# Two-hop block on one core: six token blocks sorted by expert in two chunks, two blocks dense

## The edit

`HEAD` rises from 5 to 6. The sorted blocks are ranked and scattered in two chunks: blocks 0 to 3, with routing steps in the sixth attention block, and blocks 4 and 5, in the eighth. The second chunk fills the room that the first left in each expert's last tile and then goes on in tiles behind; `NT` becomes 31 and `expert` is made from both chunks. The choice for block 6 is no longer interleaved with coefficients but run behind the last of them. Six dense items, not eight, stand ahead of the tiles, and ten, not sixteen, behind. The results of blocks 0 to 3 are loaded once 23 tiles are stored (`NT1`), those of blocks 4 and 5 after all 31; GpSimd adds blocks 0 to 2, and VectorE adds blocks 3 to 5 at its program's end. `CR` rises from 4 to 5.

```diff
-    CR = 4
+    CR = 5
...
-    HEAD = 5
-    GROUP = ((0, HEAD * TS), (HEAD * TS, HEAD * TS + TS), (HEAD * TS + TS, NK))
+    HEAD = 6
+    CH = 4
+    GROUP = ((0, CH * TS), (CH * TS, HEAD * TS), (HEAD * TS, HEAD * TS + TS), (HEAD * TS + TS, NK))
     NT = (2 * HEAD * ST + E * (TW - 1)) // TW
     STEPS_D = [(s, e) for s in range(HEAD, NS) for e in range(E)]
     ND = len(STEPS_D)
-    ITEMS = [("dense", j) for j in range(E)] + [("tile", t) for t in range(NT)] + [("dense", j) for j in range(E, ND)]
-    FIRST = E
+    NT1 = CH * ST * 2 // TW + E - 1
+    FIRST = 6
+    ITEMS = [("dense", j) for j in range(FIRST)] + [("tile", t) for t in range(NT)] + [("dense", j) for j in range(FIRST, ND)]
...
-                if t == XR:
-                    store_dense(HEAD)
             choice_v = choice_y[0:2 * N].rearrange("(v n t p) d -> n v p t d", v=2, t=TS, p=P)
-            for t in range(NT - YR, NT):
-                sp.wait_ge(y_out[t % YR], 16 * TP * (t // YR + 1))
-            for s in range(HEAD):
-                for v in range(2):
-                    sp.dma_start(yin[:, s, v], choice_v[s, v]).then_inc(yin_in[s], 16)
-            for s in range(HEAD):
+            for t1, s0, s1 in ((NT1, 0, CH), (NT, CH, HEAD)):
+                for t in range(t1 - YR, t1):
+                    sp.wait_ge(y_out[t % YR], 16 * TP * (t // YR + 1))
+                for s in range(s0, s1):
+                    for v in range(2):
+                        sp.dma_start(yin[s][:, v], choice_v[s, v]).then_inc(yin_in[s], 16)
+            store_dense(HEAD)
+            for s in range(HEAD // 2):
                 sp.wait_ge(out_added, s + 1)
                 sp.dma_start(out_v[s], x2[:, s * TS:s * TS + TS, :]).then_inc(out_done, 16)
-            for s in range(HEAD + 1, NS):
-                store_dense(s)
+            store_dense(HEAD + 1)
+            for s in range(HEAD // 2, HEAD):
+                sp.wait_ge(late_out, s - HEAD // 2 + 1)
+                sp.dma_start(out_v[s], x2[:, s * TS:s * TS + TS, :]).then_inc(out_done, 16)
...
+            half = CH * TS - 2
+            for n in range(CH * TS):
                 place_row(0, n)
-            second_ids()
-            for n in range(HEAD * TS):
+            second_ids(0)
+            for n in range(half):
+                place_row(1, n)
+            pool.wait_ge(slot_ready, 2)
+            for n in range(CH * TS, HEAD * TS):
+                place_row(0, n)
+            for n in range(half, CH * TS):
+                place_row(1, n)
+            second_ids(1)
+            for n in range(CH * TS, HEAD * TS):
                 place_row(1, n)
...
-            for s in range(HEAD):
+            for s in range(HEAD // 2):
                 part = slice(s * TS, s * TS + TS)
                 pool.wait_ge(yin_in[s], 32)
-                pool.tensor_tensor(yin[:, s, 0], yin[:, s, 0], yin[:, s, 1], ALU.add).then_inc(first_added, 1)
+                pool.tensor_tensor(yin[s][:, 0], yin[s][:, 0], yin[s][:, 1], ALU.add).then_inc(first_added, 1)
                 pool.wait_ge(first_added, s + 1)
-                pool.tensor_tensor(x2[:, part], x2[:, part], yin[:, s, 0], ALU.add).then_inc(out_added, 1)
+                pool.tensor_tensor(x2[:, part], x2[:, part], yin[s][:, 0], ALU.add).then_inc(out_added, 1)
...
+                    if p == 0 and s in (CH + 1, HEAD + 1):
+                        route_exp((s - CH - 1) // 2)
                     if p == 0 and not first:
                         post_a(s - 1, 1 - par)
-                    if p == 0 and s > HEAD:
-                        route_exp(s - HEAD - 1)
...
                         for j in range(EARLY):
                             gelu_dense(j)
                             high_dense(j)
+                        route_exp(2)
...
+                if r == 1:
+                    done = mark(dve.tensor_scalar(added, bank[:, 4, ST - E:ST], 1.0 / TW, 0.5 - 0.5 / TW, ALU.mult, ALU.add))
+                    yield
+                    dve.wait_ge(dve_step, done)
+                    done = mark(dve.tensor_scalar(added, added, ROUND, -ROUND, ALU.add, ALU.add))
+                    dve.tensor_scalar(room, tcount, float(TW), None, ALU.mult)
+                    yield
+                    dve.wait_ge(dve_step, done)
+                    done = mark(tt(added, added, tcount, ALU.subtract))
+                    yield
+                    dve.wait_ge(dve_step, done)
+                    done = mark(tt(tprod, earlier[:], added.unsqueeze(1).to_broadcast([P, E, E]), ALU.mult))
+                    yield
+                    dve.wait_ge(dve_step, done)
+                    done = mark(dve.tensor_reduce(ahead, tprod, AX_X, ALU.add))
+                    yield
+                    dve.wait_ge(dve_step, done)
+                    dve.scalar_tensor_tensor(tend2, ahead, tend[:, E - 1:E], added, ALU.add, ALU.add)
+                    dve.scalar_tensor_tensor(jump, ahead, tend[:, E - 1:E], tend, ALU.add, ALU.subtract)
+                    done = mark(tt(over, ranks, room.unsqueeze(1).to_broadcast([P, g, E]), ALU.is_ge))
+                    yield
+                    dve.wait_ge(dve_step, done)
+                    done = mark(tt(over, over, jump.unsqueeze(1).to_broadcast([P, g, E]), ALU.mult))
+                    yield
+                    dve.wait_ge(dve_step, done)
+                    done = mark(tt(over, over, tbase.unsqueeze(1).to_broadcast([P, g, E]), ALU.add))
+                    yield
+                    dve.wait_ge(dve_step, done)
+                    done = mark(dve.scalar_tensor_tensor(place[:, n0:n1, :], over, float(TW), ranks, ALU.mult, ALU.add))
...
+                if r == 0:
+                    return
...
+                done = mark(dve.scalar_tensor_tensor(tile_e, past[:, :, E - 1], -float(E), tile_e, ALU.mult, ALU.add))
+                yield
+                dve.wait_ge(dve_step, done)
+                done = mark(tt(tile_e, tile_e, tile_e2, ALU.add))
+                yield
+                dve.wait_ge(dve_step, done)
+                dve.tensor_scalar(expert[:], tile_e, float(E - 1), None, ALU.min).then_inc(expert_ready, 1)
...
-            routers = [route_b(r) for r in range(3)]
+            routers = [route_b(r) for r in range(4)]
...
-                    if s == HEAD + 1 and k == 0:
-                        route_a(0)
-                    if s == HEAD + 1 and (3 <= k < 10 or k >= 13):
+                    if s in (CH + 1, HEAD + 1) and k == 0:
+                        route_a((s - CH) // 2)
+                    if s == CH + 1 and (2 <= k < 15 or k >= 17):
                         next(routers[0], None)
-                    if last and k == 0:
-                        route_a(1)
-                    if last and k >= 5:
+                    if last and (2 <= k < 9 or 12 <= k < 18):
                         next(routers[1], None)
+                        if k != 2:
+                            next(routers[1], None)
+                    if last and k == NK - 1:
+                        route_a(2)
...
+            for _ in routers[2]:
+                pass
...
+                if EARLY <= i < FIRST:
+                    for _ in range(3):
+                        next(routers[1], None)
                 if i == CHOOSE:
-                    route_a(2)
+                    route_a(3)
                 if i > CHOOSE:
-                    next(routers[2], None)
+                    next(routers[3], None)
...
+            for s in range(HEAD // 2, HEAD):
+                part = slice(s * TS, s * TS + TS)
+                dve.wait_ge(yin_in[s], 32)
+                dve.tensor_tensor(x2[:, part], x2[:, part], yin[s][:, 0], ALU.add).then_inc(late_added, 1)
+                dve.wait_ge(late_added, s - HEAD // 2 + 1)
+                dve.tensor_tensor(x2[:, part], x2[:, part], yin[s][:, 1], ALU.add).then_inc(late_out, 1)
...
-            def rank():
-                n0, g = 0, HEAD * TS
+            def rank(r):
+                n0, n1 = GROUP[r]
                 pe.wait_ge(ranks_const, 1)
-                pe.wait_ge(sel_ready, 1)
-                flat = sel16[:, n0:g, :].rearrange("p n e -> p (n e)")
-                mm(bank[:, 4, 0:g * E], before16[:], flat, start=True, stop=False)
-                for n in range(g - 1):
-                    mm(bank[:, 4, (n + 1) * E:g * E].rearrange("p (n e) -> p n e", e=E), ones16[:],
-                       sel16[:, n0 + n, :].unsqueeze(1).to_broadcast([P, g - 1 - n, E]), start=False, stop=(n == g - 2))
-                for n in range(g):
-                    ins = mm(bank[:, 4, ST - E:ST], ones16[:], sel16[:, n0 + n, :], start=(n == 0), stop=(n == g - 1))
+                pe.wait_ge(sel_ready, r + 1)
+                mm(bank[:, 4, n0 * E:n1 * E], before16[:], sel16[:, n0:n1, :].rearrange("p n e -> p (n e)"),
+                   start=True, stop=False)
+                for n in range(n1 - 1):
+                    m0 = max(n + 1, n0)
+                    mm(bank[:, 4, m0 * E:n1 * E].rearrange("p (n e) -> p n e", e=E), ones16[:],
```

(102 more changed lines are left out.)

## What the kernel has to compute

```python
def gat(inlayer, inlayer2, adj_mat, W, b, w1, b1, w2, b2):
    h = inlayer2 @ W.T + b
    logits = (h @ w1 + b1)[:, None] + (h @ w2 + b2)[None, :]
    bias_mat = -1e9 * (1.0 - (adj_mat > 0))
    return softmax(leaky_relu(logits, 0.01) + bias_mat, axis=-1) @ inlayer

def ffn(x, gate_w, gate_b, W1, b1, W2, b2):
    probs = softmax(x @ gate_w + gate_b)
    top2_vals, top2_idx = top_k(probs, 2)      # cw: these at their places, else 0
    for e in range(8):
        out += cw[:, e:e + 1] * (gelu(x @ W1[e] + b1[e]) @ W2[e] + b2[e])
    return out

x = x + gat(layernorm(x), ...)
x = x + ffn(layernorm(x), ...)
```

## Baseline

| quantity | value |
|---|---|
| time, median of 3 (lowest to highest) | 465.38 us (464.0 to 466.45) |
| profiled execution: time, span in the profile | 465.41 us, 463.2 us |
| PE / DVE / ACT / POOL busy | 419.6 / 368.6 / 192.8 / 172.6 us |
| attention matmuls (L1255) | 512, from 48.5 to about 312 us |
| scatter to `sorted_x` (L500) | 40 indirect DMAs, 1145 ns each |
| scatter to `choice_y` (L515) | 54 indirect DMAs, 1121 ns each |
| dense items / tiles | 24 / 27 |
| GpSimd's additions to `x2` (L541, L543) | 5 of 1264 ns and 5 of 2139 ns |

### Its profile

How to read it: one execution, slowest core, us unless ns; L and a number is a source line. 1 busy time by engine, 2 the same in 40 slices (tenths; PEclk the granted TensorE clock), 3 DMA queues, 4 the chain that set the end, 5 groups by cost and what they waited for, 6 DMA issues and landing times.

```text
span 463.2 us, 6953 instructions
## 1 busy us (share of the span) xinstructions
PE 419.6 (91%) x2306; PEld 227.0 (49%) x2306; DVE 368.6 (80%) x837; ACT 192.8 (42%) x327; POOL 172.6 (37%) x212
## 2 busy tenths in 40 slices
PE   2699999999988999999997899999588899999995
PEld 2593344434423544445443345446366666656553
DVE  0347787999999999999999898965547877757786
ACT  0719941131421121121230223267566766677752
POOL 8920601102003002020000177687004777777491
PEclk9958999999999999999999999999889999999999
DMA  5999999999952999989700011111501333211552
GB/s 181 208 107 105 105 106 138 207 159 172 105 52 19 117 160 188 128 73 104 76 0 1 6 47 49 35 47 49 147 0 59 93 97 99 72 46 46 166 151 78
DMA packets 45428, 43.97 MB, mean 95 GB/s; under 512 B 4449, under 2 KB 41585, under 8 KB 45138
## 3 DMA queue, kind: packets, MB, share of 16 engines
q0 software_dynamic: 20928, 25.13, 44.8%
q1 hardware_dynamic: 23714, 18.39, 15.0%
q10 hardware_dynamic: 752, 0.02, 0.1%
HBM read 81.86 MB, written 11.99 MB: 203 GB/s over the span
## 4 chain that ended last, share of the span: by engine, by line
PE 65%; DVE 15%; ACT 9%; DMA 6%; issue 3%; ACTq 0%; SPq 0%; DVEq 0%
PE bank L1255 36%; DVE c L998 6%; DMA x<-in_x 4%; PE bank L1149 3%; DVE maskT L1073 3%; ACT maskT L644 2%; PE bank L1299 2%; PE bank L1350 2%; PE bank L1247 2%; PE bank L1245 2%; ACT x L563 2%; PE bank L1331 2%; PE bank L1246 2%; DMA share<-in_L_gnn_inlayer 2%; PE bank L1352 1%
## 5 line engine op out<-in xcount | busy, mean ns | idle before, releaser
L1255 PE MATMUL bank<-c,Y 128*128 128x512 f32 x512 | 233.1, 601 | 10.2 <-DVE c L998 9.5
L998 DVE SCALAR_TENSOR_TENSOR c<-g_row,r_col,maskT 128x512 f32<-128x512 f32 x256 | 179.0, 740 | 10.6 <-PE bank L1255 8.5
L1255 PEld LDWEIGHTS bank<-c,Y 128*128 128x128 f32 x512 | 92.3, 190 | 133.5 <-issue 75.0
L515 POOL DMA_INDIRECT choice_y<-Y,mask x54 | 60.6, 1121 | 44.5 <-DVE Y L1067 29.5
L500 POOL DMA_INDIRECT sorted_x<-rows,share x40 | 45.8, 1145 | 67.3 <-DVE share L966 55.4
L448 POOL DMA_DIRECT2D mask<-in_adj x24 | 15.5, 656 | 137.9 <-DVE maskT L763 137.9
L1073 DVE SCALAR_TENSOR_TENSOR maskT<-mask,maskT 128x1024 f16<-128x1024 f32 x24 | 33.1, 1379 | 28.5 <-ACT maskT L644 28.5
L638 ACT ACTIVATE mask<-bank,b1T 128x512 f32<-128x512 f32 x48 | 31.6, 686 | 22.3 <-PE bank L1247 22.2
L763 DVE STREAM_TRANSPOSE maskT<-mask 128x1024 uint32<-128x1024 uint32 x32 | 39.4, 1234 | 0.0
L1350 PE MATMUL bank<-w2hl,maskT 128*128 128x128 f16 x192 | 34.7, 224 | 0.0
L1351 PE MATMUL bank<-w2hl,maskT 128*128 128x128 f16 x192 | 34.5, 223 | 0.0
(11 more groups left out here) (195 smaller groups left out, 647.8 us busy)
## 6 DMA issues: line engine op xcount, KB each, us to landing
mask<-in_adj POOLq DMA_DIRECT2D x24, 512.0 KB, 18.8
mask<-in_adj POOLq DMA_DIRECT2D x32, 128.0 KB, 25.7
mask<-sorted_x SPq DMA_DIRECT2D x27, 132.0 KB, 2.5
sorted_x<-share SPq DMA_DIRECT2D x2, 1584.0 KB, 34.2
maskT<-choice_y SPq DMA_DIRECT2D x10, 256.0 KB, 5.0
share<-in_L_gnn_inlayer SPq DMA_DIRECT2D x2, 1024.0 KB, 10.1
share<-in_x POOLq DMA_DIRECT2D x8, 256.0 KB, 12.2
out<-x SPq DMA_DIRECT2D x8, 256.0 KB, 2.5
```

The lines of the kernel that those rows point to most:

```text
L515: pool.indirect_dma_start(out=choice_y, out_offset=bass.IndirectOffsetOnAxis(ap=xt_id[:, t % XR, i, D:D + 1].bitcast(U32), axis=0), in_=y_ ...
L998: dve.scalar_tensor_tensor(c[:, k % CR].rearrange("p (s i) -> p s i", i=32), g_row[:, s * ST:s * ST + ST].rearrange("p (s i) -> p s i", i= ...
L1255: mm(bank[:, par, :], Y[:, k], c[:, k % CR], start=(k == 0), stop=(k == NK - 1)).then_inc(c_used, 1)
```

## A guess before measuring

Three stages in a row were taken to bound the kernel, with TensorE full in attention. 465.4 - 24.8 + 8.6 + 1.5 - 1 + 3 + 4 = 456.7 us; less contention gives 456 us, range 450 to 462.5 us.

## On the chip

The edit saved 2.6% of the run time.

The changed kernel takes 453.24 us (median of 4 runs, 451.73 to 455.29), against 465.5 us (464.0 to 466.45) for the kernel before on the same chip. The ratio is 0.974, interval 0.971 to 0.977: 12.2 us less, 2.6 in a hundred. The profiled execution took 453.62 us; its span is 451.8 us, 11.4 us less than the 463.2 us of before.

The account below looks back on a forecast made before the run.

Parts of the forecast that it names:

- The exchange of dense items for tiles: On TensorE's path: 24 dense items fall to 16, removing 24.8 us; tiles rise from 27 to 31, adding 8.6 us.
- GpSimd's result scatters keep up: Tile stage: GpSimd's 62 result scatters keep up as the 54 did before, with no cost charged.
- Attention: Attention stage: 1.5 us charged for the second routing, about 1 us credited for the fifth coefficient slot.
- a second routing: Last attention block: about 40 more small matmuls and 14 more small VectorE operations, with TensorE full, cost 1.5 us.
- a fifth coefficient slot: Attention: the fifth slot for coefficients may give back 1 us.
- The start of the dense stage: Behind attention: VectorE's choice for block 6 in one go and ScalarE's function table change for its exponential cost 3 us.
- The second scatter in time for tile 0: Second scatter, 26 rows at 1.15 us, done at 322 to 328 us, before tile 0 is wanted at about 336.
- The end: Behind the last dense item: VectorE adds three finished blocks, six operations at about 0.68 us, 4 us in all.
- The 0.7 us credited for GpSimd adding three blocks and not five: Less contention while GpSimd adds three blocks, not five, takes the sum from 456.7 to 456 us.
- The other side: Late second-chunk slots stall TensorE at attention's end and tile 0, 15 us, for 470 us; slower by over 0.5%: chance 0.06.

## Looking back

### Why the prediction was right, and which term was mis-sized

The kernel became 12.2 us faster (465.5 to 453.2 us), and the main cause is the one that was forecast: eight dense items (one expert over a block of 512 tokens) of 3.1 us fewer on TensorE for four tiles (256 sorted tokens of one expert) of 2.15 us more. TensorE's last dense item starts 17.3 us sooner (457.5 to 440.1 us); 11.4 us of it reached the end of the profiled execution. The exchange was not run alone; it is read from landmarks of the two traces. Forecast were 456 us: attention came out 4.4 us and the dense items 1.1 us better than that, the tail 1.9 us and the tiles 0.9 us worse (0.7 us of the forecast belongs to no stage).

- **The exchange of dense items for tiles: right.** Forecast -24.8 and +8.6 us. The dense items behind the tiles shrank by 19.7 us, with six fewer; the two fewer ahead of the tiles are 6.2 us of the stage from attention to the tiles. The four tiles cost 9.5 us in the profiled execution, 0.84 us of it a wait that the forecast had excluded. It said that GpSimd's result scatters keep up. They did so neither before nor after: GpSimd needs about 2.8 us for a tile's two scatters (1.10 us each and 0.30 us ahead of each), TensorE 2.15 us for the tile, and GpSimd's last scatter ended 29 us behind the start of the last tile in the kernel before and 29.6 us in the changed one. With 31 tiles the backlog reached the last reload. Five variants with the same items showed 8.7 us and no such wait, two others waits of 0.5 and 0.7 us.
- **Attention: mis-sized, the term that put the forecast too high.** It charged 1.5 us for a second routing (ranking the second chunk's tokens by expert) and credited 1 us for a fifth coefficient slot. Attention became 3.9 us shorter instead. The charge itself was right: the last attention block, with the second routing in it, took 34.1 us and not 32.7 us. What was put at nothing is the first routing, whose block took 33.9 us and not 38.9 us. The forecast had read how many small VectorE operations are added, and not that the change also spreads the first routing: one step between two coefficients where there were two. With this pace put into the kernel before, the time fell from 465.7 to 462.8 us and attention ended 2.8 us sooner; TensorE's idle time for coefficients in that block fell from 4.5 to 2.3 us. With the old pace put back into the changed kernel, attention ended 2.6 us later, and the routing block was still 2.9 us shorter than before; the first chunk, smaller and one block earlier, may be the reason, but was not tried alone. The fifth slot alone gave the kernel before no shorter attention (time ratio 0.9986); taken from the changed kernel it cost 1.0 us of attention.
- **The start of the dense stage: right in size, in part by luck.** Forecast +3 us, for VectorE's choice of block 6 in one go and ScalarE's table change. The 3.9 us gained in attention were gone by the first second layer (314.5 us before, 314.7 us after): ScalarE still had two items' gelu to do and then a table load for block 6's exponential ahead of the last eviction, and TensorE, which stood 2.35 us for that eviction, then worked at a granted clock of 0.50 for 3.2 us. An execution of the same code without that low clock, and with a shorter one at 332 us, reached tile 26 2.4 us sooner. By tile 26 a net 3.0 us had been given back (7.1 us ahead, where 3.9 and 6.2 would make 10.1). Moving the exponential behind the eviction gave 451.7 us. What VectorE's choice cost was not tried.
- **The second scatter in time for tile 0: right.** It ended at 316.5 us, earlier than the 322 to 328 us forecast, and the rows were there when tile 0 was wanted at 327.6 us. It rests on the split: with the first chunk's scatter held back until the second was ready, TensorE waited 34.2 us and the kernel took 486.7 us.
- **The end: forecast +4 us, measured +5.9 us, and for another reason.** Counted were six additions of 0.68 us on VectorE. They ran as said (443.0 to 447.1 us), but leaving them out gained nothing (453.9 us), nor did keeping TensorE's clock up (453.0 us), nor adding and storing one block earlier (453.5 us). What ends last is GpSimd. Behind its last addition, which starts at 441.2 us, its drain lasts until 451.5 us, 1.9 us beyond the stores; and from its first result scatter at 344.2 us on it is never idle for more than 1.3 us. Before, its last addition started 6.1 us ahead of the last dense item's second layer (451.4 and 457.5 us), and the dense stage hid the backlog and the drain; now it starts 1.1 us behind it (441.2 and 440.1 us).

The 0.7 us credited for GpSimd adding three blocks and not five were not tried alone. The other side, slots or rows too late for TensorE, did not occur: the second slots were ready at 291.7 us, 16 us before attention ended.

### What to carry to other kernels

When small dependent steps are woven into a loop that feeds TensorE, look at their pace and not only at their number: one between two feeds, not two, was worth 2 to 3 us here. When a stage is cut, look at what it was hiding on the other engines, here GpSimd's backlog of scatters and its closing drain, before pricing the new tail by the engine that ends last in the chain. Where leaving work out gains nothing, compare the last instructions of each queue over all the runs, and ask for each engine since when it has not waited. Before a difference of 2 us between two traces is put down to an edit, look at the granted clock in both.

### What the runs showed of the hardware

- GpSimd's closing drain takes long in this program. It ended 8.1 us behind the last addition's end in the kernel before and its variants (94 indirect DMAs in all) and 9.1 us behind in the changed kernel and its variants (110 indirect DMAs); the drain at the start of the program took 168 ns. What it waits for, and whether the number of indirect DMAs makes it longer, stays open. The Trainium skill ("VectorE: DVE Perf Modes", The DRAIN you can't avoid) calls the drains of a program's start and end a constant of about 12 ns on all engines; SyncE's 13 ns agree with it. GpSimd's 10.4 us do not, nor do ScalarE's 1.9, TensorE's 1.2 and VectorE's 0.7 us in the changed kernel, and here the measurement decides.
- At the end of the changed kernel TensorE's granted clock fell to 0.50, the lower of its two levels, at 444.3 us, behind the end of its work at 442 us. This cost nothing: with TensorE kept busy and the clock at 1.00 the end came no sooner.
- At the start of the dense stage the low clock did cost time. The same matmuls, from the last block's eviction to the first second layer, took 3.2 us in the changed kernel's trace (0.50 from 311.2 to 314.7 us) and 2.0 us in an execution of the same code at 1.00, after the same 2.35 us of standing idle in both.
